# Loading two row tiles and the weights first, and moving the input scale and the other tiles' statistics behind them

### What is the reference?

```python
xn = layernorm(x, g_in)
q = (xn @ Wq).reshape(b, n, H, DH).transpose(0, 2, 1, 3) * scale
kv = xn @ Wkv
k, v = (kv[..., :DH], kv[..., DH:])
k = jnp.concatenate([nk, k], axis=1)
v = jnp.concatenate([nv, v], axis=1)
sim = jnp.einsum('bhid,bjd->bhij', q, k) + bias
sim = jnp.where(causal_mask, neg, sim)
sim = jnp.where(mask_p[:, None, None, :], sim, neg)
attn = jax.nn.softmax(sim, axis=-1)
out = jnp.einsum('bhij,bjd->bhid', attn, v)
...
return layernorm(out @ Wo, g_out)
```

### Which lines change?

Ahead of the branch only two row tiles, the input scale and the key, value and query weights are loaded, on a semaphore of their own; the seven small loads and the other six row tiles come behind the bias loads. VectorE takes the statistics of two tiles, normalises tile 0, and later takes those of the other six, between the small setup work and the first softmax. The weights are used unscaled: the input scale is applied by ScalarE in the copy of the transposed rows (two copies per tile instead of one), and the query scale in the copy of the queries. The mask is reduced as 32-bit words. GpSimd skips two sets of fills that only the general form needs, and does three index fills later. ScalarE runs one square root ahead of the branch. The router weights are scaled behind the first tile's softmax. The diff without its small parts:

```diff
...
             sp.dma_start(mask_u8, mask).then_inc(ld_mask, 16)
             for t in range(2):
-                sp.dma_start(x_l[t * QL:(t + 1) * QL, :, :], late_x[t, KEY0:S, :, :]).then_inc(ld_x[0], 16)
+                sp.dma_start(x_l[t * QL:(t + 1) * QL, 0:2, :], late_x[t, KEY0:S, 0:2, :]).then_inc(ld_x[0], 16)
             for dst, src in (
-                (gin[:, :], g_in), (wkv_r, wkv.rearrange("(k p) n -> p k n", p=P)),
-                (wq_s, wq.rearrange("(k p) n -> p k n", p=P)), (nb_bc[:, :], null_bias.partition_broadcast(P)),
-                (nk_col[0:DH, :], null_kv[0:1, :].rearrange("a d -> d a")),
-                (nk_col[DH:P, :], null_kv[0:1, :].rearrange("a d -> d a")),
-                (nv_col[0:DH, :], null_kv[1:2, :].rearrange("a d -> d a")),
-                (nv_col[DH:P, :], null_kv[1:2, :].rearrange("a d -> d a")),
-                (gout[:, :], g_out), (router[:, :, :], router_t.rearrange("(k p) e -> p k e", p=P)),
+                (gin[:, :], g_in), (wkv_r, wkv.rearrange("(k p) n -> p k n", p=P)), (wq_s, wq.rearrange("(k p) n -> p k n", p=P)),
             ):
-                sp.dma_start(dst, src).then_inc(ld_w, 16)
+                sp.dma_start(dst, src).then_inc(ld_q, 16)
+
+            def load_small():
+                for dst, src in (
+                    (nb_bc[:, :], null_bias.partition_broadcast(P)),
+                    (nk_col[0:DH, :], null_kv[0:1, :].rearrange("a d -> d a")),
+                    (nk_col[DH:P, :], null_kv[0:1, :].rearrange("a d -> d a")),
+                    (nv_col[0:DH, :], null_kv[1:2, :].rearrange("a d -> d a")),
+                    (nv_col[DH:P, :], null_kv[1:2, :].rearrange("a d -> d a")),
+                    (gout[:, :], g_out), (router[:, :, :], router_t.rearrange("(k p) e -> p k e", p=P)),
+                ):
+                    sp.dma_start(dst, src).then_inc(ld_w, 16)
+
             general = branch(sp)
 
             with sp.If(general):
+                load_small()
                 for s in h_st:
                     sp.sem_inc(s, 16)
                 sp.wait_ge(ld_x[0], 32)
...
                 sp.dma_start(v_null, null_kv[1:2, :].rearrange("a d -> (a d)").partition_broadcast(P)).then_inc(ld_bias, 16)
                 sp.dma_start(pen_u8.rearrange("p (b k) -> p b k", b=B),
                              mask.rearrange("a (b s) -> (a b) s", s=S)[:, KEY0:S].partition_broadcast(P)).then_inc(l_pen, 16)
+                load_small()
+                for t in range(2):
+                    sp.dma_start(x_l[t * QL:(t + 1) * QL, 2:NTW, :], late_x[t, KEY0:S, 2:NTW, :]).then_inc(ld_rest, 16)
                 sp.dma_start(wo_s, wo.rearrange("(j p) n -> p j n", p=P)).then_inc(ld_wo, 16)
                 sp.dma_start(big_w[:, :], w1).then_inc(ld_w1, 16)
 
...
                 last = c == NTW - 1
                 pe.wait_ge(q_ev, 2 * c + 2)
                 pe.wait_ge(k_ev, c + 1)
+                if c == 0:
+                    pe.wait_ge(gsetup, 3)
                 late_scores(c, 0)
                 if not last:
                     turn_late_x(c + 1)
...
                 search_and_table()
                 experts(TILES, False)
             with pe.Else():
-                pe.wait_ge(setup, NSETUP)
-                pe.wait_ge(gsetup, 5)
                 turn_late_x(0)
+                pe.wait_ge(ld_q, 48)
+                pe.wait_ge(setup, 1)
                 project_late_kv(0)
                 project_late_q(0)
                 for c in range(NTW):
...
             def late_rows(c):
                 act.wait_ge(x_ps, c + 1)
-                act.copy(xt_l, bank[7][:, 0:D].rearrange("p (k t) -> p k t", k=KD)).then_inc(x_ev, 1)
+                for k in range(KD):
+                    a = act.activation(xt_l[:, k, :], bank[7][:, k * P:(k + 1) * P], ACT.Copy, scale=gin[:, k:k + 1])
+                a.then_inc(x_ev, 1)
 
             def late_keys(c):
                 act.wait_ge(k_ps, c + 1)
...
             def late_queries(c):
                 for n, a in enumerate((1, 0)):
                     act.wait_ge(q_ps, 2 * c + n + 1)
-                    act.copy(q_l[:, 4 * a:4 * a + 4, :], bank[a].rearrange("p (j t) -> p j t", j=4)).then_inc(q_ev, 1)
+                    act.activation(q_l[:, 4 * a:4 * a + 4, :], bank[a].rearrange("p (j t) -> p j t", j=4), ACT.Copy,
+                                   scale=DH ** -0.5).then_inc(q_ev, 1)
 
             act.wait_ge(const, NCONST)
+            act.activation(act_warm[:, :], eps_col[:, :], ACT.Sqrt)
             general = branch(act)
             with act.If(general):
                 act.sem_inc(exped, NSIM)
...
                 act.activation(ex, ex, ACT.Exp).then_inc(lexp, 1)
             with act.Else():
                 act.wait_ge(xvar, 1)
-                act.activation(rstd_l[:, 0:NTW], mv_l[:, 0:NTW, 1], ACT.Sqrt, bias=eps_col[:, 0:1]).then_inc(xsd, 1)
+                act.activation(rstd_l[:, 0:2], mv_l[:, 0:2, 1], ACT.Sqrt, bias=eps_col[:, 0:1]).then_inc(xsd, 1)
+                act.wait_ge(ld_q, 48)
                 late_rows(0)
                 late_keys(0)
                 late_queries(0)
+                act.wait_ge(xvar, 2)
+                act.activation(rstd_l[:, 2:NTW], mv_l[:, 2:NTW, 1], ACT.Sqrt, bias=eps_col[:, 0:1]).then_inc(xsd, 1)
                 for c in range(NTW):
                     attend_late(c)
 
...
             dve.wait_ge(ld_mask, 16)
             mv = mask_u8.rearrange("p (b s) -> p b s", b=B)
-            dve.tensor_reduce(early_f[:, :], mv[:, :, 0:KEY0], mybir.AxisListType.XY, ALU.max).then_inc(early, 1)
+            words = mask_u8.bitcast(I32).rearrange("p (b s) -> p b s", b=B)
+            dve.tensor_reduce(early_f[:, :], words[:, :, 0:KEY0 // 4], mybir.AxisListType.XY, ALU.max).then_inc(early, 1)
             dve.wait_ge(early, 1)
-            dve.tensor_copy(early_i[:, :], early_f[:, :]).then_inc(early, 1)
+            dve.tensor_scalar(early_i[:, :], early_f[:, :], 0.0, None, ALU.is_gt).then_inc(early, 1)
             def scale_weights():
                 dve.wait_ge(const, NCONST)
                 dve.tensor_copy(iota_f[:, :], iota_i[:, :]).then_inc(setup, 1)
                 dve.tensor_scalar(rev8[:, :], iota_i[:, 0:8], -1.0, 8.0, ALU.mult, ALU.add).then_inc(setup, 1)
+                dve.wait_ge(ld_q, 48)
                 dve.wait_ge(ld_w, 16 * NLD)
                 for k in range(KD):
                     dve.tensor_scalar(wq_s[:, k, :], wq_s[:, k, :], gin[:, k:k + 1], DH ** -0.5, ALU.mult, ALU.mult).then_inc(setup, 1)
...
                 assert at[0] == LDV + last
 
             LDV = 8
-            LDV0 = 2
+            LDV0 = 3
 
             def late_attention():
                 dve.wait_ge(ld_x[0], 32)
-                for c in range(NTW):
+                for c in range(2):
                     st = dve.bn_stats(st_l[:, c, :], x_l[:, c, :])
                 st.then_inc(gch0, 1)
                 dve.wait_ge(gch0, 1)
-                for c in range(NTW):
+                for c in range(2):
                     st = dve.bn_aggr(mv_l[:, c, :], st_l[:, c, :])
                 st.then_inc(xvar, 1)
-                scale_weights()
+                dve.wait_ge(xsd, 1)
+                dve.reciprocal(rstd_l[:, 0:2], rstd_l[:, 0:2]).then_inc(gch0, 1)
+                dve.wait_ge(gch0, 2)
+                normalise_late(0)
+                dve.wait_ge(ld_q, 48)
+                dve.tensor_copy(wk_s.rearrange("p k (h d) -> p k h d", h=2), wkv_r[:, :, 0:DH].unsqueeze(2).broadcast_to([P, KD, 2, DH])).then_inc(setup, 1)
+                dve.wait_ge(const, NCONST)
+                dve.tensor_copy(iota_f[:, :], iota_i[:, :]).then_inc(setup, 1)
+                dve.tensor_scalar(rev8[:, :], iota_i[:, 0:8], -1.0, 8.0, ALU.mult, ALU.add).then_inc(setup, 1)
+                dve.wait_ge(ld_w, 16 * NLD)
                 for t in range(2):
                     dve.tensor_copy(bias_l[t * DH:(t + 1) * DH, :, QL].rearrange("p (u m) -> p u m", u=2),
                                     nb_bc[t * DH:(t + 1) * DH, :].rearrange("p (m t u) -> p t u m", t=2, u=2)[:, t, :, :]).then_inc(gsetup, 1)
...
                 dve.tensor_scalar(at_null, ones[:, :], nv_col[:, 0:1], None, ALU.mult).then_inc(gsetup, 1)
                 dve.wait_ge(l_pen, 16)
                 dve.tensor_scalar(pen_l, pen_u8.rearrange("p (b k) -> p b k", b=B), BIG, -BIG, ALU.mult, ALU.add).then_inc(gsetup, 1)
-                dve.wait_ge(xsd, 1)
-                dve.reciprocal(rstd_l[:, 0:NTW], rstd_l[:, 0:NTW]).then_inc(gch0, 1)
-                dve.wait_ge(gch0, 2)
-                normalise_late(0)
-                dve.wait_ge(gconst, 2)
-                dve.wait_ge(gsetup, 5)
-                for c in range(NTW):
+                dve.wait_ge(ld_rest, 32)
+                for c in range(2, NTW):
+                    st = dve.bn_stats(st_l[:, c, :], x_l[:, c, :])
+                st.then_inc(gch0, 1)
+                dve.wait_ge(gch0, 3)
+                for c in range(2, NTW):
```

(50 more changed lines are left out.)

### What did one profiled run look like?

How to read it: one execution, slowest core, us unless ns; L and a number is a source line. 1 busy time by engine, 2 the same in 40 slices (tenths; PEclk the granted TensorE clock), 3 DMA queues, 4 the chain that set the end, 5 groups by cost and what they waited for, 6 DMA issues and landing times.

```text
span 614.3 us, 11343 instructions
## 1 busy us (share of the span) xinstructions
PE 541.7 (88%) x3716; PEld 460.6 (75%) x3716; DVE 323.8 (53%) x970; ACT 231.8 (38%) x651; POOL 245.9 (40%) x394
## 2 busy tenths in 40 slices
PE   0499999772499999997999999999999999999885
PEld 0488888652489999996887897888888777777664
DVE  3467677749322333671535945444444424666655
ACT  0145445450011111112554335555555534444342
POOL 6312112004211112102834637555555257777860
PEclk9999999895599999999999999999999979999999
DMA  7950000059496552323359004555665423555552
GB/s 169 412 216 2 2 2 1 2 205 411 150 339 225 172 180 53 103 86 93 90 170 327 13 10 120 156 155 158 163 162 152 127 76 106 166 181 177 166 181 71
DMA packets 53204, 88.27 MB, mean 144 GB/s; under 512 B 11250, under 2 KB 43891, under 8 KB 51604
## 3 DMA queue, kind: packets, MB, share of 16 engines
q1 hardware_dynamic: 45028, 65.29, 30.7%
q0 software_dynamic: 8112, 22.16, 14.8%
HBM read 62.38 MB, written 25.04 MB: 142 GB/s over the span
## 4 chain that ended last, share of the span: by engine, by line
PE 71%; POOL 8%; DVE 8%; issue 5%; DMA 5%; ACT 2%; SPq 1%; DVEq 0%; POOLq 0%; ACTq 0%
PE psum L1246 10%; PE psum L1401 9%; PE psum L1482 9%; PE psum L1257 8%; POOL arena L881 7%; PE psum L1127 5%; PE psum L1099 5%; PE psum L1496 5%; PE psum L1411 4%; PE psum L1474 2%; DMA arena<-x,row_tok 2%; POOL iota_i L910 1%; PE psum L1107 1%; PE psum L1429 1%; DMA arena<-x 1%
## 5 line engine op out<-in xcount | busy, mean ns | idle before, releaser
L881 POOL DMA_INDIRECT arena<-x,row_tok x71 | 68.1, 960 | 51.7 <-PE psum L1474 44.6
L881 POOL DMA_INDIRECT arena<-y_sorted,pos_k_i x64 | 64.7, 1011 | 34.8 <-POOL iota_i L910 17.8
L1482 PE MATMUL psum<-big_w,arena 128*128 x284 | 72.9, 379 | 0.0
L1246 PEld LDWEIGHTS psum<-arena,big_w 128*128 128x128 f32 x512 | 62.1, 199 | 2.8 <-issue 1.2
L1246 PE MATMUL psum<-arena,big_w 128*128 128x128 f32 x512 | 62.5, 283 | 1.5 <-DVE arena L2423 1.5
L1762 ACT ACTIVATE arena<-psum,arena 128x128 f32<-128x128 f32 x64 | 18.2, 368 | 118.8 <-PE psum L1246 89.0
L1401 PE MATMUL psum<-arena,big_w 128*128 128x256 f32 x256 | 62.5, 395 | 0.5 <-ACT arena L1845 0.5
L1545 PE MATMUL psum<-big_w,arena 128*128 x256 | 62.9, 379 | 0.0
L1482 PEld LDWEIGHTS psum<-big_w,arena 128*128 128x128 f32 x284 | 53.9, 191 | 7.0
L1257 PE MATMUL psum<-arena 128*128 128x256 f32 (+1 forms) x256 | 57.7, 380 | 0.0
L1401 PEld LDWEIGHTS psum<-arena,big_w 128*128 128x128 f32 x256 | 49.3, 199 | 8.4 <-ACT arena L1845 1.1
(11 more groups left out here) (320 smaller groups left out, 970.5 us busy)
## 6 DMA issues: line engine op xcount, KB each, us to landing
y_sorted<-arena SPq DMA_DIRECT2D x71, 128.0 KB, 2.6
big_w<-w SPq DMA_DIRECT2D x8, 1024.0 KB, 4.9
tokens<-x SPq DMA_DIRECT2D x4, 1024.0 KB, 13.1
x<-tokens SPq DMA_DIRECT2D x16, 256.0 KB, 2.7
z_kept<-arena SPq DMA_DIRECT2D x16, 256.0 KB, 3.1
out<-arena SPq DMA_DIRECT2D x16, 256.0 KB, 2.6
y_late<-arena SPq DMA_DIRECT2D x16, 128.0 KB, 1.7
big_w<-expert_w_t SPq DMA_DIRECT2D x1, 2048.0 KB, 7.5
```

The costliest lines, as they stand in the source:

```text
L881: pool.indirect_dma_start(dst, None, rows, bass.IndirectOffsetOnAxis(ap=idx, axis=0)).then_inc(done, 16)
L1246: mm = pe.matmul(bank[1 + 2 * u + f // 4][:, (f % 4) * P:(f % 4 + 1) * P], big_w[:, c:c + P], g_t[:, k, :], start=k == 0, stop=k == KD - 1)
L1482: mm = pe.matmul(bank[2 + i % RT][:, 0:2 * M1], c_gt[i % RT][:, k, :], mgu_s[:, k, bass.ds(e, 1), :].rearrange("p a m -> p (a m)"), start= ...
```

### How fast was the old version?

| what | before |
|---|---|
| median of 3 runs | 615.02 us (614.76 to 616.68) |
| profiled execution | 616.07 us |
| its span | 614.3 us |
| mean granted TensorE clock | 0.965 |
| PE busy | 541.7 us (88%) |
| DVE busy | 323.8 us (53%) |
| ACT busy | 231.8 us (38%) |
| POOL busy | 245.9 us (40%) |

### What did the forecast say?

Setup, not TensorE, was taken to bound the first 34 us. Rows issued at 15.8, landing 6.5 and VectorE's work put the second projection at 27.3 us against 34.31: 7.0 us gained, 608.0 us forecast, range 604.0 to 611.5.

### Faster or slower?

Run time went down by 0.71%.

The changed kernel takes 611.53 us (median; 609.09 to 616.18), the kernel before 615.73 us in the same runs. The ratio is 0.9929, with a 95% interval of 0.9911 to 0.9948: 4.4 us less. The profiled execution of the changed kernel spans 609.8 us, against 614.3 before.

What follows compares the result with a forecast made beforehand.

Steps and rivals of the forecast that it cites:

- the start was bound by setup and not by TensorE: First 34 us: loads in one queue, late branch entry and VectorE's weight scaling set the pace; mask reduction of 3.34 us quartered.
- all loads were issued ahead of the branch: Kernel start before the change: one queue issues every load before the branch, and engines reach its other side late.
- a gain at the start is kept to the end: From the second query projection at 34.31 us on, TensorE works without gaps, so the 7.0 us should reach the kernel's end.
- the late rows and their statistics set the second projection: Second query projection: VectorE first takes the six late tiles' statistics, six eighths of 2.71 us, so the last load sets the start.
- the time of the rows: Last six row tiles before the second projection: issued at about 15.8 us, landed at 22.3.
- Two terms: Loads before the second projection: about 4.0 us to issue the small loads, and 6.5 us for the rows to land.
- VectorE's subtraction is the last thing the second projection waits for: Second query projection: it waits for VectorE's first subtraction; add, maximum and subtraction take 2.1 us, ending at about 27.3.
- The sum: Start of the second query projection: load issue, landing and VectorE's work add up to about 27.3 us against 34.31.
- The slow clock behind the gap: Second query projection: after idle TensorE it may run at the first's pace, 4.98 instead of 3.84 us, held by the range.
- two scaled copies per tile are free: ScalarE's copies of the transposed rows: two scaled ones in place of one per tile fit into its idle time.

### Why the forecast had the direction right and the size too large

The forecast was 608.0 us, 7.0 less than before. The kernel takes 611.5, 4.4 less, at the very edge of the range of 604.0 to 611.5.

- **That the start was bound by setup and not by TensorE: right, and the main cause of the gain.** In the kernel before, VectorE scaled weights from 17.1 to 20.6 us in front of the first transpose. With the scaling alone moved into ScalarE's copies, that kernel got 2.8 us faster by the times (ratio 0.9955, 0.9931 to 0.9979) and 1.7 by the trace, of the 4.4 us of the whole change. The mask reduced as words adds 1.4 to 1.7: with the bytes put back into the changed kernel its second query projection started at 30.85 us instead of 29.44, and the kernel took 0.9957 of the time before instead of 0.9929. The two shares come from different kernels and need not add up: in the changed kernel the scaling wasn't put back, and there the second tile waits for rows and not for VectorE's setup. Nor was the small setup work (1.4 us, 20.5 to 21.9), which now comes behind the first normalisation, tried alone. The forecast's remark that all loads were issued ahead of the branch was wrong: the bias loads came behind it, from 9.6 us.
- **That a gain at the start is kept to the end: right.** The output projection of the first tile starts 3.4 us sooner (34.63 against 37.98), and that of the last tile too (112.89 against 116.24). TensorE's work isn't without gaps up to there, as the forecast had it (it waits 2.99 us in front of the last one), but the gain passes through. The profiled span is 4.5 us shorter; the further 1.3 us comes from the last tile's output projection itself, and was not forecast:

```profile
116.24 5.38 PE L1127 MATMUL psum<-arena 128*128 128x256 f32 x16 [2.99 <-DVE arena L2046]
112.89 3.69 PE L1139 MATMUL psum<-arena 128*128 128x256 f32 x16 [2.99 <-DVE arena L2072]
```

  The first row is the kernel before, the second the changed one. Behind the same 2.99 us of idle TensorE, the profiled kernel before ran at a granted clock of 0.72 from 116 to 122 us, and the changed one at 1.00. The traces of two other kernels show the slow stretch too (scales in the copies alone: 0.77 from 116 to 122; all rows loaded first: 0.72 from 110 to 116), those of four don't. Each trace is one execution, and no run tested why. So part of the outcome is luck: the 3.35 us alone, taken from 615.02, would give some 611.7 us (an estimate), just outside the range.
- **That the late rows and their statistics set the second projection: right, but the time of the rows by luck.** The rows were forecast to be in at 22.3 us, and were at 23.0. Two terms missed and cancelled: the seven small loads took 6.4 us to issue (10.3 to 16.7) instead of 4.0, so that the last rows were issued at 18.0 instead of 15.8, and the rows, in two loads of 384 KB instead of two of 512, landed in 5.1 us instead of 6.5. With their statistics alone moved behind the first softmax, the second projection started at 24.8 us instead of 29.4 and the ratio to the kernel before fell from 0.9929 to 0.9852 (0.9816 to 0.9888), 4.7 us less. This wait, with the slow clock behind it, is where half of the head start went: the first projection was 9.4 us earlier, the second 4.9.
- **That VectorE's subtraction is the last thing the second projection waits for: wrong.** The sum put the projection at 27.3 us, at the end of that subtraction. The subtraction ended at 28.1, and TensorE itself wasn't ready: behind the normalisation of tile 1 it had transposes, scores and key projection to do, 3.45 us from 25.99 to 29.44. With 13 products of constants put into TensorE's gap, which kept the clock at 1.00, this work took 2.11 us (26.03 to 28.14); at that pace it would have ended at 28.1 as well. The 1.3 us between 28.1 and 29.4 are the slow clock's.
- **The slow clock behind the gap: foreseen, but put at nothing in the sum and too low, at 1.1 us, in the range.** TensorE, idle for 3.3 us, came back at a granted clock of 0.50. The transposes, scores and key projection lost 1.3 us by it, and the second projection 1.5 (5.35 us instead of 3.84). With the 13 products in the gap, the projection took 3.79 us, the output projection started at 31.76 instead of 34.63, 2.9 us sooner, and the kernel took 609.1 us (ratio 0.9887, 0.9845 to 0.9928). Together with the 0.8 us by which the subtraction ended late, these are the 3.6 us between the output projection as the forecast would have it (31.0: 27.3 and the 3.7 that it took from the second projection before) and as measured (34.63).
- **That two scaled copies per tile are free: nearly.** They cost nothing where TensorE runs without gaps (the tile period is 11.5 us in both kernels); at the start ScalarE's copy is on the path, and takes 0.63 us instead of 0.37.

The splitting of the loads, the largest part of the edit, brought nothing by itself: with all eight row tiles loaded and measured first, and all else as in the changed kernel, the ratio was 0.9931 (0.9906 to 0.9956) against 0.9929. It let TensorE start 4.5 us earlier, only to wait for the rows that had been put last, and to come back from the wait at half clock; with all rows first the first output projection started 1.7 us sooner (32.95 against 34.63).

### What carries over to other kernels?

An earlier first tile is worth only as much as the second tile can follow: when loads are reordered, list what the second step needs, and put what only the third needs behind it in the engine's program as well as in the queue. A wait of 3 us on TensorE can cost 2.9 us more than its length, if it comes back at half clock, as here; in the sum, price the work behind a new gap by rows of the slow stretch (5.2 us for a query projection here, not 3.8). Folding a scale into a copy that has to be made anyway takes it off the critical setup nearly for free (0.3 us here).

### What did the runs show of the hardware that wasn't expected?

VectorE reaches the first instruction of its branch long after the value it branches on, and not at a fixed distance. Its first instruction there (a marker fill, with the two row tiles loaded first and the decision at 3.6 us) started at 10.86 us and the statistics right behind it, so the rows weren't waited for. With the decision at 5.9 us (mask by bytes) the statistics started at 10.85, the same time. With all eight row tiles loaded first and the decision at 3.6 us the marker came at 12.55, and with the seven small loads ahead as well and the decision at 6.0 us (the kernel before) the statistics came at 13.61. In these traces the entry moved with how much was queued on the DMA engines, by 1.7 us for the six further row tiles (12.55 against 10.86), and not with the decision. Packets of the instruction queues in two windows fit that. The kernel before, from 11 to 14 us:

```profile
q8 instruction: 1, 0.02, 3.4%
q14 instruction: 3, 0.02, 2.7%
```

The changed kernel, from 6 to 9 us:

```profile
q8 instruction: 1, 0.02, 2.8%
q14 instruction: 3, 0.02, 2.0%
```

The kernel before has none from 6 to 11 us. Which engine these packets serve isn't shown. That VectorE waits for its code behind the data loads is argued from this, not shown; no run took the branch away.

SyncE's issue of a load isn't of fixed length either: the 8 KB load of the null bias took 0.47 us in the kernel before, 1.94 in the changed one, and 5.42 with all rows and the bias loads issued ahead of it. The kernel before had all rows ahead of it too, but not the bias loads. With the loads unchanged it ranged from 1.23 to 1.94 over four traces (late statistics behind the softmax, 28 and 13 products, and the changed kernel).

The granted clock of the profile misses slow TensorE work at the start. The first query projection took 5.17 us before and 5.21 in the changed kernel, against 3.84 for the second before, at a listed clock of 1.00 throughout:

```profile
26.00:28.00 2.00, 2.00 (x12) 2.00 (x11) 0.00 (x0) 0.00 (x0) 0.00 (x0) 1.00 0.53 229
28.00:30.00 2.00, 2.00 (x18) 2.00 (x18) 0.00 (x0) 0.58 (x1) 0.00 (x0) 1.00 0.83 360
```

These are stretches of the first projection before the change: 12 passes in 2 us, then 18, at the same listed clock. Nor does a wait of one length always cost the same: 2.99 us of idle ahead of the last tile's output projection was followed by 0.72 before and by 1.00 in the changed kernel.

A 128x128 fp32 product is issued as two passes of about 0.12 us (28 products gave 56 records and 6.5 us).
